# Self-attention's output projection computed by row tiles, with the attention rows stationary

**Profile.** The page is one execution under the profiler, slowest core; times in us unless marked ns, Lnnn a source line. Parts: engine busy times, 40 slices in busy tenths (PEclk is TensorE's granted clock), DMA queues, the critical chain, the costliest instruction groups (busy, mean ns, idle before and its releaser), DMA issues.

```text
span 498.6 us, 10127 instructions
## 1 busy us (share of the span) xinstructions
PE 477.9 (96%) x4160; PEld 359.6 (72%) x4160; DVE 357.0 (72%) x760; ACT 218.0 (44%) x336; POOL 197.6 (40%) x190
## 2 busy tenths in 40 slices
PE   8699999999989999999999999999999999988996
PEld 3476767777767887777787778778777776654554
DVE  4877787775687974468885646987556876769995
ACT  4666565643553222233332333231333224356896
POOL 4333445260000699998324000140300052317896
PEclk9999999999999999999999999999999999998999
DMA  4725243420330011111000000000000000000112
GB/s 117 213 36 142 62 104 70 127 83 1 128 105 3 21 44 43 42 43 33 1 2 0 2 1 0 1 1 1 0 1 2 1 1 0 1 0 24 42 36 72
DMA packets 21341, 20.08 MB, mean 40 GB/s; under 512 B 9136, under 2 KB 17200, under 8 KB 21296
## 3 DMA queue, kind: packets, MB, share of 16 engines
q1 hardware_dynamic: 20832, 18.98, 13.7%
q10 hardware_dynamic: 464, 0.46, 0.3%
HBM read 15.76 MB, written 2.10 MB: 36 GB/s over the span
## 4 chain that ended last, share of the span: by engine, by line
PE 84%; DVE 9%; issue 2%; ACT 2%; POOL 1%; DMA 1%; ACTq 0%; POOLq 0%; DVEq 0%
PE psum L1217 17%; PE psum L1219 15%; PE psum L1218 15%; PE psum L392 8%; PE psum L1465 7%; PE psum L1575 7%; PE psum L1509 4%; PE psum L1305 3%; PE psum L1283 3%; PE psum L1373 2%; DVE hid L1073 2%; ACT pT_sb L646 1%; PE psum L1541 1%; PE psum L389 1%; DVE rowf L1078 1%
## 5 line engine op out<-in xcount | busy, mean ns | idle before, releaser
L1134 DVE TENSOR_REDUCE small<-psum 128x8 f32<-128x512 f32 x32 | 22.1, 690 | 65.2 <-PE psum L1575 65.1
L711 ACT CAST oT_hi<-psum 128x512 fp32r<-128x512 f32 x64 | 34.4, 589 | 67.8 <-PE psum L1465 67.6
L486 POOL TENSOR_TENSOR rstd<-veps,power 128x4 f32<-128x4 f32 (+1 forms) x11 | 13.8, 1253 | 115.7 <-DVE mv L864 115.7
L1217 PE MATMUL psum<-oT_hi,wo_hi 128*128 128x512 f32 x128 | 55.7, 435 | 0.0
L1217 PE MATMUL psum<-hT_hi,wq_hi 128*128 128x512 f32 x128 | 51.3, 400 | 0.1
L1219 PE MATMUL psum<-oT_lo,wo_hi 128*128 128x512 f32 x128 | 50.9, 397 | 0.0
L916 DVE TENSOR_TENSOR qT_sb<-psum,cosq 128x512 f32<-128x512 f32 x64 | 43.8, 684 | 9.7 <-PE psum L1219 9.5
L1218 PE MATMUL psum<-oT_hi,wo_lo 128*128 128x512 f32 x128 | 50.6, 396 | 0.0
L816 ACT COPY pT_sb<-psum 128x512 f32<-128x512 f32 x32 | 18.8, 588 | 72.2 <-PE psum L392 72.2
L1219 PE MATMUL psum<-hT_lo,wq_hi 128*128 128x512 f32 x128 | 50.1, 391 | 0.0
L1218 PE MATMUL psum<-hT_hi,wq_lo 128*128 128x512 f32 x128 | 50.0, 391 | 0.0
(11 more groups left out here) (154 smaller groups left out, 1073.8 us busy)
## 6 DMA issues: line engine op xcount, KB each, us to landing
stage<-a_wq SPq DMA_DIRECT2D x8, 256.0 KB, 3.5
stage<-a_wo SPq DMA_DIRECT2D x8, 256.0 KB, 3.3
wgv<-f_wgvT SPq DMA_DIRECT2D x4, 512.0 KB, 3.8
stage<-f_wgvT SPq DMA_DIRECT2D x8, 256.0 KB, 2.6
out<-xres SPq DMA_DIRECT2D x16, 128.0 KB, 1.7
xres<-x SPq DMA_DIRECT2D x3, 512.0 KB, 4.6
kbd<-kraw SPq DMA_DIRECT2D x48, 32.0 KB, 2.1
wdown<-f_woutT SPq DMA_DIRECT2D x4, 256.0 KB, 4.2
```

Of the source, the lines that this page charges most:

```text
L711: nc.scalar.copy(o_rows(oT_hi, g, s, e), bank(4 + e).rearrange("p (t h q) -> p t h q", t=2, h=GH)).then_inc(p2_oh, 1)
L1134: nc.vector.tensor_reduce(small[:, 4, 0:CB], ps, AX.X, ALU.max).then_inc(p2_mx, 1)
L1217: nc.tensor.matmul(dst, w_hi, m_hi, start=k == 0, stop=False)
```

**Starting point.**

| | before |
|---|---|
| time, median of 3 runs | 499.29 us (498.83 to 499.52) |
| profiled execution: its time / its span | 500.36 us / 498.6 us |
| TensorE (PE) busy | 477.9 us (96%), 4160 matmuls |
| weight loads (PEld) busy, overlapping PE | 359.6 us (72%), 4160 |
| VectorE (DVE) busy | 357.0 us (72%) |
| ScalarE (ACT) busy | 218.0 us (44%) |
| GpSimd (POOL) busy | 197.6 us (40%) |
| share of PE in the chain of work that ended last | 84% |
| mean granted TensorE clock | 0.997 |

**Reference program.**

```python
# x: (32, 64, 256); three residual blocks one after the other
x = x + cross_attention(layernorm(x), ctx)
x = x + self_attention(layernorm(x))
x = x + bit_mlp(x)

def self_attention(x):                     # 16 heads of 128, 4 groups of k and v
    q, k, v = x @ Wq, x @ Wk, x @ Wv       # with rotary factors on q and k
    o = softmax(q @ k.T * scale) @ v       # within each batch element of 64 rows
    return o.reshape(b, n, 16 * 128) @ Wo  # (2048, 256): the output projection
```

**Modification.**

`project_o` takes a row tile `t` and a group `g` of four heads: 128 rows of the attention output are stationary (high or low part), 256 columns of the weight stream, and y comes out in rows, in the bank halves from which VectorE reads. The copy on ScalarE and the turn on TensorE are dropped. The unit of work is a value product's half (two tiles), projected one pair later; so `oT_hi` and `oT_lo` shrink to two half-chunk buffers, and the projection starts in pair 3 of the first chunk instead of pair 4. VectorE adds y to the residual two tiles at a time, in pairs 2 and 3, and for the last chunk in the MLP's steps 1 and 2. The order of gate products and remaining projections after the last chunk is changed too. The buffers `hidr` and `hidT` are allocated in another scope.

```diff
-        def projected(c, i, first):
-            if i < 4 and first:
-                return [], []
-            b, g = (c - 1, AG - 2 + i // 2) if i < 4 else (c, i // 2 - 2)
-            h = GH * g + 2 * (i % 2)
-            return ([(b, h), (b, h + 1)], []) if i == 3 else ([(b, h)], [(b, h + 1)])
+        def projected(c, i, first):
+            if i < 3:
+                return None if first else (c - 1, AG - 2 + (i + 1) // 2, (i + 1) % 2)
+            return c, (i - 3) // 2, (i - 3) % 2
...
-            def project_o(c, h):
-                g = h // GH
-                pe.wait_ge(p2_ol, (c * AG + g) * CT + CT)
-                for m in range(KD):
-                    ms = slice(m * P, (m + 1) * P)
-                    last = three_passes(bank(6 + m), wo_hi[:, h, ms], wo_lo[:, h, ms],
-                                        oT_hi[:, g % 2, h % GH, :], oT_lo[:, g % 2, h % GH, :], h, AH)
-                if h == AH - 1:
+            def project_o(c, g, t):
+                s, cs = t // 2, slice(t % 2 * P, (t % 2 + 1) * P)
+                y = psum[:, 6 + s, t % 2 * D:(t % 2 + 1) * D]
+                pe.wait_ge(p2_ol, (c * AG + g) * CT + 2 * s + 2)
+                if g == 0 and t % 2 == 0 and c >= 1:
+                    pe.wait_ge(p2_x, (c - 1) * CT + 2 * s + 2)
+                for h in range(GH):
+                    a = GH * g + h
+                    nc.tensor.matmul(y, oT_hi[:, s, h, cs], wo_hi[:, a, :], start=a == 0 and t % 2 == 0, stop=False,
+                                     skip_group_check=True)
+                    nc.tensor.matmul(y, oT_hi[:, s, h, cs], wo_lo[:, a, :], start=False, stop=False,
+                                     skip_group_check=True)
+                    last = nc.tensor.matmul(y, oT_lo[:, s, h, cs], wo_hi[:, a, :], start=False, stop=a == AH - 1,
+                                            skip_group_check=True)
+                if g == AG - 1 and t % 2 == 1:
                     last.then_inc(p2_y, 1)
...
-            def transpose_y(c):
-                pe.wait_ge(p2_ye, c + 1)
-                for j in range(CT):
-                    for m in range(KD):
-                        last = transpose(psum[:, 6 + j // 2, (j % 2) * D + m * P:(j % 2) * D + (m + 1) * P],
-                                         yT_sb[:, m, j * P:(j + 1) * P], ident[:, :])
-                last.then_inc(p2_yt, 1)
...
-                    if j == 2:
-                        transpose_y(CHUNKS - 1)
...
-                    if i == 4 and not first:
-                        pe.wait_ge(p2_x, c * CT)
-                    for b, h in early:
-                        project_o(b, h)
+                    if unit:
+                        project_o(unit[0], unit[1], 2 * unit[2])
...
-                    if i < PAIRS - 1 or more:
-                        for b, h in late:
-                            project_o(b, h)
+                    if unit and (i < PAIRS - 1 or more):
+                        project_o(unit[0], unit[1], 2 * unit[2] + 1)
...
-            def evacuate_yT(c):
-                act.wait_ge(p2_y, c + 1)
-                nc.scalar.copy(yT_sb[:, :, :], bank(6, 2)).then_inc(p2_ye, 1)
...
-            def update_residual(c):
-                dve.wait_ge(p2_yt, c + 1)
-                for j in range(CT):
+            def update_residual(c, half):
+                dve.wait_ge(p2_y, 2 * c + half + 1)
+                for j in (2 * half, 2 * half + 1):
...
-                        if j == 2:
-                            update_residual(CHUNKS - 1)
+                        if j == 1 or j == 2:
+                            update_residual(CHUNKS - 1, j - 1)
                         hidden_max(j)
...
-                    if i == 3 and not first:
-                        update_residual(c - 1)
+                    if (i == 2 or i == 3) and not first:
+                        update_residual(c - 1, i - 2)
...
-            c, g, h = CHUNKS - 1, AG - 1, GH * (AG - 2)
-            project_o(c, h)
+            c, g = CHUNKS - 1, AG - 1
+            project_o(c, g - 1, 2)
             weight_v(c, g, 0)
-            project_o(c, h + 1)
-            project_o(c, h + 2)
+            project_o(c, g - 1, 3)
+            gate_value(0, 1)
             weight_v(c, g, 1)
-            gate_value(0, 1)
-            project_o(c, h + 3)
+            project_o(c, g, 0)
+            project_o(c, g, 1)
             gate_value(1, 0)
             gate_value(1, 1)
-            project_o(c, h + 4)
-            project_o(c, h + 5)
+            project_o(c, g, 2)
             gate_value(2, 0)
-            project_o(c, h + 6)
+            project_o(c, g, 3)
             gate_value(2, 1)
-            project_o(c, h + 7)
             transpose_hidden(0)
```

More of the change, by code:

```diff
@@ L151, in build @@
             v_sb = sb2("v_sb", [P, CT, AG * AD])
-            oT_hi = sb2("oT_hi", [P, 2, GH, CR], F32R)
-            oT_lo = sb2("oT_lo", [P, 2, GH, CR], F32R)
+            oT_hi = sb2("oT_hi", [P, 2, GH, 2 * P], F32R)
+            oT_lo = sb2("oT_lo", [P, 2, GH, 2 * P], F32R)
             norm_w = sb2("norm_w", [P, D])
@@ L159, in build @@
             ys = sb2("ys", [P, 2, D])
+            hidr = sb2("hidr", [P, 2, FH])
+            hidT = sb2("hidT", [P, 2, FH], BF16)
         with ExitStack() as p3:
@@ L165, in build @@
             hid = sb3("hid", [P, 2, FH])
-            hidr = sb3("hidr", [P, 2, FH])
-            hidT = sb3("hidT", [P, 2, FH], BF16)
         psum = es.enter_context(nc.psum_tensor("psum", [P, 8, 512], F32))
@@ L260, in build @@
         p2_ol = sem("p2_oT_lo_ready")
-        p2_y = sem("p2_yT_ready")
-        p2_ye = sem("p2_yT_in_sbuf")
-        p2_yt = sem("p2_y_ready")
+        p2_y = sem("p2_y_halves_ready")
         p2_x = sem("p2_residual_updated")
@@ L292, in build @@
         s2_sb = sc_sb[:, 0, CR:2 * CR]
-        yT_sb = sc_sb[:, 1, :].rearrange("p (c r) -> p c r", c=KD)
         pT2 = pT_sb[:, :, :].rearrange("p g (t n) -> p g t n", t=CT)
@@ L324, in attended, with o_rows @@
             return [(c, i // 2 - 1, i % 2)]
-        def o_rows(t, g, s, e):
-            rows = t[:, g % 2, :, :].rearrange("p h (s t e q) -> p s e t h q", s=2, t=2, e=2)
-            return rows[:, s, e, :, :, :]
+        def o_rows(t, s, e):
+            return t[:, s, :, :].rearrange("p h (t e q) -> p e t h q", t=2, e=2)[:, e, :, :, :]
         def projected(c, i, first):
-            if i < 4 and first:
-                return [], []
-            b, g = (c - 1, AG - 2 + i // 2) if i < 4 else (c, i // 2 - 2)
-            h = GH * g + 2 * (i % 2)
-            return ([(b, h), (b, h + 1)], []) if i == 3 else ([(b, h)], [(b, h + 1)])
+            if i < 3:
+                return None if first else (c - 1, AG - 2 + (i + 1) // 2, (i + 1) % 2)
+            return c, (i - 3) // 2, (i - 3) % 2
         def centred_at(d):
@@ L710, in evacuate_o @@
                 act.wait_ge(p2_o, (c * AG + g) * 2 + s + 1)
-                nc.scalar.copy(o_rows(oT_hi, g, s, e),
+                nc.scalar.copy(o_rows(oT_hi, s, e),
                                bank(4 + e).rearrange("p (t h q) -> p t h q", t=2, h=GH)).then_inc(p2_oh, 1)
@@ L804, in phase_2 @@
                         sum_slices(i)
-                    if i == 3 and not first:
-                        evacuate_yT(c - 1)
                     if i == PAIRS - 1 and not first:
@@ L831, in _ @@
                 evacuate_o(CHUNKS - 1, AG - 1, j // 2, j % 2)
-            phase_3([-1, 0, 1])
-            evacuate_yT(CHUNKS - 1)
-            phase_3(range(2, TILES + 2))
+            phase_3(range(-1, TILES + 2))
         @block.vector
@@ L1013, in o_low @@
                 dve.wait_ge(p2_oh, (c * AG + g) * CT + 2 * s + e + 1)
-                nc.vector.tensor_tensor(o_rows(oT_lo, g, s, e),
+                nc.vector.tensor_tensor(o_rows(oT_lo, s, e),
                                         bank(4 + e).rearrange("p (t h q) -> p t h q", t=2, h=GH),
-                                        f32(o_rows(oT_hi, g, s, e)), ALU.subtract).then_inc(p2_ol, 1)
+                                        f32(o_rows(oT_hi, s, e)), ALU.subtract).then_inc(p2_ol, 1)
             def weight_scales():
@@ L1459, in weight_v @@
                     pe.wait_ge(p2_ve, c * CT + 2 * s + 2)
-                if s >= 1 or g >= 1:
+                if c >= 1 or s >= 1 or g >= 1:
                     pe.wait_ge(p2_ol, (c * AG + g) * CT + 2 * s)
@@ L1565, in phase_2 @@
                     n = c * PAIRS + i
-                    early, late = projected(c, i, first)
-                    if first and i == 4:
+                    unit = projected(c, i, first)
+                    if first and i == 3:
                         pe.wait_ge(s_pieceused, N_ATT)
@@ L1624, in phase_2 @@
                         project_q(c, 2 * i + 3)
-                    if i == 3 and not first:
-                        transpose_y(c - 1)
                     if i < 2 and not first:
```

**After the run.** Change in run time: -0.3%.

The changed kernel takes 497.88 us (median of 12 executions) against 499.42 us before (median of 12): a ratio of 0.997 with a 95% interval of 0.9957 to 0.9984, that is 0.8 to 2.1 us faster. The forecast was 496.4 us: the direction held, the gain came out at about half.

What follows compares the result with a forecast made beforehand. TensorE was taken to bound the attention chunks, VectorE the MLP's first steps. The hand-over's 3.0 us, already including the loop's 0.9, was the whole saving, giving 496.3; predicted 496.4 us, range 494.2 to 499.0.

Steps and rivals of the forecast that it cites:

- its 0.9 us: Attention loop as a whole: gains a little under 1 us, from 2.7 lost, 2.6 given back and about 0.9 of filled wait.
- Hand-over: Where the MLP begins: VectorE goes on with tile 2 at 440.4 instead of 443.5; 3.0 us saved, the loop's 0.9 included.
- Twice as many passes of half the width: Projection on TensorE: 768 passes of 256 columns for 384 of 512, about 0.007 us more per pair, 2.7 us lost.
- The forecast's rival: Projection in the loop: weight loads make short passes 0.130 us, costing 7.7 us, time about 504; no separate chance given.
- Turns leaving TensorE in three chunks: Attention loop: eight turns per chunk, about 0.9 us, leave TensorE; three chunks give back 2.6 us.
- The first unit of projection in the first chunk: Pair 3 of the first chunk: projection fills TensorE's 0.96 us wait for the softmax, worth about 0.9 us.

**Why the gain was half of the forecast.**

The measured gain of 1.5 us has one main cause: the hand-over from the last chunk's projection to the MLP, where VectorE no longer waits 2.99 us for a copy and a turn of y. With copy, turn and late addition put back for the last chunk alone, the kernel took 499.89 us, as long as before (ratio 1.0005, 0.9992 to 1.0019), against 497.88 us for the changed kernel. The attention loop contributes no net gain: dropping the turns gave back 2.7 us there, and the narrower passes and two late softmax products took 2.9 us.

The gain was half of the forecast because the loop did not bring its 0.9 us. The step that failed is the filling of a wait with a unit of projection.

- **Hand-over: right.** Tile 2's maximum is VectorE's first work in the MLP after it has added the last of y. The forecast had it 3.0 us earlier, of which 0.9 came from the loop, so 2.1 from the hand-over itself, and took this saving through to the end. In the traces the distance from the last scores to that maximum fell from 28.86 us (414.48 to 443.34) to 23.85 (417.15 to 441.00); of these 5.0 us two units of projection, 2.9 us, had only moved into the loop, and 2.1 us remain. From the last scores to the last matmul the difference is the same 5.0 us (79.47 against 74.46). Copy, turn and late addition were put back together, so the share of each stays open.
- **Twice as many passes of half the width: right.** The forecast was 0.120 us a pass and 0.007 us lost for each long pass split in two, 2.7 us in all. The passes measured 0.119 us, and the loop lost 0.08 us a pair, with twelve splits in each: 0.007 us a split, some 2.2 us over the 27 pairs measured, which hold 324 of the 384 splits. The forecast's rival, that a weight load for every 256 columns would stretch a pass to 0.130 us, did not come about. The Trainium skill, "TensorE: Matmul & The Clock Gate", section "Back-to-back issue gap", gives 262 cycles for 256 columns and 518 for 512, so splitting costs 6 cycles; that is an estimate of 1.0 us for 384 splits at 2.4 GHz, and the traces here agree in sign and show 2.2 us for 324 splits, well over twice as much a split.
- **Turns leaving TensorE in three chunks: right.** The forecast was 2.6 us. With eight turns put back into each of the three chunks the kernel took 500.16 us; that is 2.3 us more than the changed kernel in the medians and 2.6 us in the trace.
- **The first unit of projection in the first chunk, forecast to fill "the 0.96 us that TensorE waited there for the softmax" and to bring about 0.9 us: this step failed.** The wait remained, 0.98 us. The unit was issued ahead of the q projection, on VectorE q's product stands ahead of the softmax's sum, and so VectorE stood idle for 1.59 us until q was projected, and the softmax ended later by nearly as much as the unit took. The forecast treated the wait as a gap with a fixed end, but its end hung on work that the filler itself delayed. With that one unit put behind the q and k projections the wait vanished, and the kernel took 496.37 us, 1.5 us under the changed kernel. That this is just the time forecast is chance: the filled wait was worth 0.6 us more than forecast, and the next point's loss was not forecast at all. The Trainium skill, "TensorE: Matmul & The Clock Gate", section "Architectural detail: the array is 16× 32×32, not 1× 128×128", says that VectorE's queue is strictly first in, first out; the trace agrees, with those 1.59 us in front of a product whose input was late, while the sum behind it needed nothing from TensorE and had its input from 144.63 on, 1.5 us before it started.
- **A loss that the forecast did not have.** Twice, at the end of the first chunk and in the second, the softmax's last product on VectorE took over 1.1 us instead of 0.69, and TensorE lost about 0.35 us each time behind it (section on the hardware, below). So the loop lost 0.2 us net (2.2 and 0.7 lost, 2.7 gained), where 0.9 of gain was forecast. That 1.1 us is the difference between the 3.0 us forecast and the 1.9 us that the traces show; the medians have 1.5 us.
- **The size of the first trace.** The 3.3 us between the spans of the first trace of the kernel before and the trace of the changed kernel overstate the gain. In the former the granted clock fell to 0.86 between 449 and 461 us; a second trace of the same kernel, at full clock there, is 1.0 us shorter. The forecast did not use the difference, but whoever explains the change from that pair of traces explains too much.

**What to carry to other kernels.**

A wait on the busiest engine is not a hole to be filled until it is known what ends it: put filler behind everything that the waited-for engine still needs from the busy one (here that alone was worth 1.5 us). Removing a round trip (copy, turn, wait) pays most at a hand-over, where the next stage hangs on it (2.0 us for one); within a loop bound by TensorE it pays its own time on TensorE and no more (2.3 us for three). Compare stages by the distance between the same instruction's starts in both traces, and take a second trace of the base before explaining a difference of a few microseconds.

**What the runs showed of the hardware.**

A short wait of TensorE costs more than its idle time: 0.98 us shown, 1.4 us lost in front of the turn in the first chunk. Ahead of the wait the last pass runs out its 0.39 us, where the next would have started after 0.23, and behind it the four turns take 0.60 us to the next start instead of 0.35 (148.74 to 149.09 where TensorE did not wait). The same 0.60 us stands behind the turns that start 0.1 us late at 184.12 and 198.35, where no idle time is shown at all; so TensorE lost some 0.35 us at each.

VectorE and GpSimd got in each other's way. The softmax's last product reads two operands from SBUF and runs beside GpSimd's quantisation of the MLP's weights. In the changed kernel, VectorE's product and GpSimd's instruction:
```profile
182.92 1.15 DVE L1137 TENSOR_TENSOR sc_sb<-sc_sb,small 128x512 f32<-128x512 f32 x1
```
```profile
182.91 1.94 POOL L525 TENSOR_SCALAR stage<-stage 128x512 f32<-128x512 f32 x1
```
and the same pair in the second trace of the kernel before:
```profile
180.23 0.69 DVE L1151 TENSOR_TENSOR sc_sb<-sc_sb,small 128x512 f32<-128x512 f32 x1
```
```profile
180.37 2.35 POOL L531 TENSOR_SCALAR stage<-stage 128x512 f32<-128x512 f32 x1
```
In these pairs whichever started first, if only by 0.01 us, ran at its usual length (0.69 and 1.94 us), and the other took 0.4 to 0.5 us longer. In the changed kernel it was VectorE, and TensorE's turn came late behind it; in the kernel before it was GpSimd, on which nothing hung. It happened to VectorE again at 197.17 (1.12 us), and at nearly the same places in the traces of the three variants of the changed kernel. The kernel before has one such product too, at 224.54 (1.10 us), but there its pair was no longer than the same pair a chunk later (9.21 against 9.22 us). The Trainium skill, "SBUF — State Buffer", section "Who interferes with whom", says that a VectorE instruction with two SBUF inputs contends with a GpSimd instruction that reads SBUF, and the same page's section "Summary: rules for kernel authors" that the second one is blocked until the first is finished. These four rows agree on the contention, but not on its length: VectorE's product was over at 184.07, while the GpSimd instruction lasted until 184.85 (spans of GpSimd are rough). Three more products of the changed kernel, started 0.25 to 0.39 us behind a GpSimd instruction, took 0.91, 0.78 and 0.77 us. All five slowed ones ended 1.15 or 1.16 us after that instruction's start, whether it lasted 1.5 or 1.94 us, as if VectorE got its 0.69 us from 0.47 us on; products started 0.6 us or more behind one took the usual 0.69 us. No run moved GpSimd's work to test it, so the 0.7 us put down to it rests on the traces alone.
